# Transposes in the 64-row form through the ring of PSUM bank pairs, and two PSUM banks for z

## The chip, the cores and the metric

The kernel runs on one core of one Trainium2 chip. The metric is the device time of one execution in microseconds, as the median of several runs. TensorE (PE), VectorE (DVE), ScalarE (ACT), GpSimd (POOL) and the DMA queues run side by side and wait for each other by semaphores.

## What is computed

For 512 samples, 32 ids each pick a row of 64 numbers from 32 tables. For each of the 496 pairs of rows (p, q) the kernel forms p K q with a 64x64 matrix K of that pair. The 496 results and 16 dense inputs go through three layers.

```python
e = jnp.stack([tbl_0[ids[:, 0]], ..., tbl_31[ids[:, 31]]], axis=1)      # 512 x 32 x 64
row_idx, col_idx = np.triu_indices(32, k=1)
z = jnp.einsum('bpe,fpe,bpf->bp', e[:, row_idx, :], kernel, e[:, col_idx, :])
h = jnp.concatenate([z, dense_ctx], axis=1)
h = jnp.maximum(h @ W_top1 + b_top1, 0.0)
h = jnp.maximum(h @ W_top2 + b_top2, 0.0)
y = h @ W_top3
```

## The kernel before

The samples go in two sweeps of 256. The 32 rows of a sample are taken as 16 couples of two rows, 128 numbers. A couple of a sweep is gathered by four indirect DMAs of GpSimd (L256), samples on partitions. `transpose` (L400 to L412) turns it on TensorE, two transposes of 128x128 into the one bank `t_ps`, and `keep_couple` (L283 to L286) lets ScalarE copy the 256 columns to `x_t`. The next couple's transposes wait for that copy. From here on "couple 13" is couple number 13 (from 0) of a sweep.

The work on pairs is a list of 136 units, `UNITS`. A unit has up to two tiles of couple k with the couples before it. `contract` (L414 to L432) multiplies 64-row halves of `x_t` with `k_sb`, the upper half into one bank and the lower half into another, on the two halves of the array side by side: 8 matmul records for a full unit (two passes of float32 for each of four matmuls), 4 for a unit of one tile, 8 for a unit of diagonals. `multiply` (L342 to L380) lets VectorE multiply what stands in the two banks with `x_t` into `prod`, a ring of 16 groups of 512 columns. `sum_batch` (L434 to L451) adds up the 64 numbers of each pair for eight groups at a time: matmuls with `pick`, 32 columns wide, into strips of the one bank `z_ps`, 16 records. 64 (or 60) such groups fill a block; `keep_block` copies it to `z_sb`, and the first sums of the next block wait for that copy. There are four blocks, two in each sweep.

A unit needs a pair of banks of `y_ps`. There are three pairs, handed round in the order of a list of uses, so a use waits until the use three places before it has been read:

```python
USES = plan_uses()
SLOT = {use: i % Y_SLOTS for i, use in enumerate(USES)}
BEFORE = {use: USES[i - Y_SLOTS] for i, use in enumerate(USES) if i >= Y_SLOTS}
```

The uses are the units and the three layers of each sweep. `wait_for_banks` (L387 to L398) turns `BEFORE` into a wait: for a unit, for VectorE's product (`prod_done`). TensorE goes through the units in order: the transposes that `TRANSPOSES_AT[n]` names, the contraction of unit n, the sums in `SUMS_AFTER[n]` (three units later than their products at the least), and a layer where one is due. From couple 9 on, and in the second sweep, a couple is transposed at least two units before it is needed; couples 0 to 8 of the first sweep right before.

Eight banks of PSUM are in use: six of `y_ps`, one `z_ps`, one `t_ps`.

Of the kernel before, what the change touches and what calls it, by code (L numbers as in the profile page):

```python
# [5 lines left out]
F32 = mybir.dt.float32  # L6
# [3 lines left out]
COPY = mybir.ActivationFunctionType.Copy  # L10
RELU = mybir.ActivationFunctionType.Relu

P = 128
FEATURES, EMB, BATCH = 32, 64, 512
# [6 lines left out]
BANK = 512  # L21
STRIP = 32
# [4 lines left out]
WIDTHS = [n * P for _, n in SWEEPS]  # L27
# [57 lines left out]
def block_of(g):  # L85

    return next(n for n, b in enumerate(BLOCKS) if b.first <= g < b.first + b.groups)


def places(groups):  # L90

    last = STRIP // 2 - (BLOCK_GROUPS - groups)
    return [(c, i) for i in range(STRIP // 2) for c in range(STRIPS) if c < STRIPS - 1 or i < last]


def unit_of_group(g):

    return next(n for n, u in enumerate(UNITS) if u.col + u.size >= (g + 1) * BANK)
# [43 lines left out]
def plan_transposes():  # L142

    at = [[] for _ in UNITS]
    for s in range(len(SWEEPS)):
        need = {k: next(n for n, u in enumerate(UNITS) if u.sweep == s and u.k == k) for k in range(1, COUPLES)}
        need[0] = need[1]
        place = len(UNITS)
        for k in reversed(range(COUPLES)):
            early = need[k] if s == 0 and k < 9 else max(0, min(need[k] - 2, place - 1))  # L150
            place = early
            at[early].insert(0, (s, k))
    return at


TRANSPOSES_AT = plan_transposes()


def couples_before(s, k):

    return s * COUPLES + k


def plan_uses():

    uses = []
    for n in range(len(UNITS)):
        uses.append(("unit", n))
        if n in LAYER1_AFTER:
            uses.append(("layer1", LAYER1_AFTER[n]))  # L170
        if n in LAYER2_AFTER:
            uses.append(("layer2", LAYER2_AFTER[n]))
        if n in LAYER3_AFTER:
            uses.append(("layer3", LAYER3_AFTER[n]))
    return uses + [("layer1", LAST), ("layer2", LAST), ("layer3", LAST)]
# [7 lines that stand above are left out]
def build(nc, ids, tables, kpairs, dense_rows, w1, b1, w2, b2, w3, out):  # L183

    ctx = ExitStack()
    with ctx:
        def sb(name, shape, dt=F32):
            return ctx.enter_context(nc.sbuf_tensor(name, shape, dt))

        def sem(name):  # L190
            return ctx.enter_context(nc.semaphore(name))

        ids_sb = sb("ids_sb", [P, BTILES, FEATURES], I32)
        x_rows = sb("x_rows", [P, BTILES, FEATURES * EMB])
        ident = sb("ident", [P, P])
# [4 lines left out]
        z_sb = sb("z_sb", [P, len(BLOCKS), BANK])  # L200
# [7 lines left out]
        y_sb = sb("y_sb", [1, BATCH])  # L208

        y_ps = ctx.enter_context(nc.psum_tensor("y_ps", [P, Y_SLOTS, 2, BANK], F32))  # L210
        z_ps = ctx.enter_context(nc.psum_tensor("z_ps", [P, BANK], F32))
        t_ps = ctx.enter_context(nc.psum_tensor("t_ps", [P, BANK], F32))

        def x_of(s):

            c0, n = SWEEPS[s]
            return x_t[:, COUPLES * c0 * P:COUPLES * (c0 + n) * P].rearrange("p (k n) -> p k n", n=n * P)
# [9 lines left out]
        transposed = sem("transposed")  # L227
        x_ready = sem("x_ready")
# [3 lines left out]
        z_ready = sem("z_ready")  # L232
# [47 lines left out]
        @block.scalar  # L280
        def _(act):

            def keep_couple(s, k):  # L283

                act.wait_ge(transposed, couples_before(s, k) + 1)
                nc.scalar.activation(x_of(s)[:, k, :], t_ps[:, 0:WIDTHS[s]], COPY).then_inc(x_ready, 1)  # L286

            def keep_block(i):

                b = BLOCKS[i]  # L290
                act.wait_ge(summed, max(n for n, at in ENDS_BLOCK.items() if at == i) + 1)
                nc.scalar.activation(z_sb[0:b.rows, i, :], z_ps[0:b.rows, :], COPY).then_inc(z_ready, 1)  # L292

            def layer1(s):

                w, slot = WIDTHS[s], SLOT["layer1", s]
                act.wait_ge(weights_in, n_weights)
                for n in range(H1T):
                    if n % 2 == 0:
                        act.wait_ge(h1_sum, 2 * s + n // 2 + 1)  # L300
                    nc.scalar.activation(h1_t[:, n, 0:w], y_ps[:, slot, n // 2, n % 2 * w:(n % 2 + 1) * w], RELU,  # L301
                                         bias=b1_sb[:, n:n + 1]).then_inc(h1_ready, 1)

            def layer2(s):

                w, slot = WIDTHS[s], SLOT["layer2", s]
                for m in range(H2T):
                    act.wait_ge(h2_sum, H2T * s + m + 1)
                    nc.scalar.activation(h2_t[:, m, 0:w], y_ps[:, slot, m, 0:w], RELU,  # L309
                                         bias=b2_sb[:, m:m + 1]).then_inc(h2_ready, 1)  # L310

            def layer3(s):

                c0, w, slot = SWEEPS[s][0], WIDTHS[s], SLOT["layer3", s]
                act.wait_ge(out_sum, s + 1)
                nc.scalar.activation(y_sb[:, c0 * P:c0 * P + w], y_ps[0:1, slot, 0, 0:w], COPY).then_inc(out_ready, 1)  # L316

            for n in range(len(UNITS)):
                for s, k in TRANSPOSES_AT[n]:
                    keep_couple(s, k)  # L320
                for i in SUMS_AFTER[n]:
                    if i in ENDS_BLOCK:
                        keep_block(ENDS_BLOCK[i])
                if n in LAYER1_AFTER:
                    layer1(LAYER1_AFTER[n])
                if n in LAYER2_AFTER:
                    layer2(LAYER2_AFTER[n])
                if n in LAYER3_AFTER:
                    layer3(LAYER3_AFTER[n])
            layer1(LAST)  # L330
            layer2(LAST)
            layer3(LAST)
# [55 lines left out]
        def _(pe):  # L388

            def wait_for_banks(*use):  # L390

                kind, n = BEFORE.get(use, (None, None))
                if kind == "unit":
                    pe.wait_ge(prod_done, n + 1)
                if kind == "layer1":
                    pe.wait_ge(h1_ready, H1T * (n + 1))
                if kind == "layer2":
                    pe.wait_ge(h2_ready, H2T * (n + 1))  # L398
                if kind == "layer3":
                    pe.wait_ge(out_ready, n + 1)  # L400

            def transpose(s, k):

                c0, w = SWEEPS[s][0], SWEEPS[s][1]
                pe.wait_ge(gathered[s][k], 16 * 2 * w)
                before = couples_before(s, k)
                if before:
                    pe.wait_ge(x_ready, before)
                for c in range(w):
                    last = nc.tensor.transpose(t_ps[:, c * P:(c + 1) * P],  # L410
                                               x_rows[:, c0 + c, k * P:(k + 1) * P], ident[:, :])
                last.then_inc(transposed, 1)  # L412

            def contract(n):  # L414
# [20 lines left out]
            def sum_batch(i):  # L435

                first, end = BATCHES[i]
                b = BLOCKS[block_of(first)]
                at = places(b.groups)
                pe.wait_ge(prod_done, unit_of_group(end - 1) + 1)  # L440
                if first == b.first and block_of(first):
                    pe.wait_ge(z_ready, block_of(first))
                for g in range(first, end):
                    strip, place = at[g - b.first]
                    ends = all(c != strip for c, _ in at[g - b.first + 1:])
                    from_ = g % RING * BANK
                    last = nc.tensor.matmul(  # L447
                        z_ps[strip * STRIP:(strip + 1) * STRIP, :],
                        pick[:, STRIP - 2 - 2 * place:2 * STRIP - 2 - 2 * place], prod[:, from_:from_ + BANK],
                        start=(place == 0), stop=ends, tile_position=(0, strip * STRIP))  # L450
                last.then_inc(summed, 1)  # L451
# [134 lines left out]
```

## Time and profile before

| what | value |
|---|---|
| median of 3 runs | 253.37 us (253.35 to 253.45) |
| profiled execution, its own time | 252.79 us |
| its span, first to last instruction | 251.0 us |
| TensorE matmul busy | 222.7 us, 89% |
| VectorE busy | 152.2 us, 61% |
| ScalarE busy | 21.5 us, 9% |
| GpSimd busy (gathers) | 121.5 us, 48% |

The time of an execution is a little longer than the span. An engine's busy time is the union of its instructions. A matmul record's duration contains its way through the array, so records that follow each other overlap; the distance of their starts is the pace. "PE" in a row is the matmul, "PEld" the load of its weights. The clock that the profile shows as granted to TensorE is full in all 40 slices.

### The profile page before, as it was taken

Reading aid. Unit: us, or ns where it says so; the run is one execution under the profiler, and the core shown is the slowest. Engines: PE = TensorE matmul, PEld = TensorE weight load, DVE = VectorE, ACT = ScalarE, POOL = GpSimd, SP = SyncE. Lnnn points to the kernel's source line nnn. Section 1 sums busy time; section 2 is a strip of 40 time slices with the busy share of each in tenths; the row PEclk is TensorE's granted clock in tenths of the full one; section 3 lists DMA queues with packets and bytes.
Section 4 is the critical chain, followed back from the end, with each engine's and each line's share of the span. In section 5 each row is a group of like instructions: output and inputs, shape, how many; then the busy total and the mean of one; then the engine's idle time right before and its main releaser. Section 6 shows DMA issues by size and latency. Waiting matters only on the chain.

```text
span 251.0 us, 3968 instructions
## 1 busy us (share of the span) xinstructions
PE 222.7 (89%) x1688; PEld 137.0 (55%) x1688; DVE 152.2 (61%) x154; ACT 21.5 (9%) x51; POOL 121.5 (48%) x133
## 2 busy tenths in 40 slices
PE   0024689999999999999999999999999999999896
PEld 0003465655555655655547865565655565565484
DVE  0001275677878788788763246778877976878300
ACT  2000010000000100000101211000001000000012
POOL 5777777777777777777777777700000000000000
PEclk9999999999999999999999999999999999999999
DMA  6999811111111111111111111100000000000000
GB/s 237 402 394 397 288 26 30 26 26 29 26 30 26 29 26 26 29 26 29 26 26 29 26 26 29 26 5 4 0 3 0 3 0 0 3 0 3 0 0 0
DMA packets 6594, 14.51 MB, mean 58 GB/s; under 512 B 2721, under 2 KB 2849, under 8 KB 6322
## 3 DMA queue, kind: packets, MB, share of 16 engines
q1 hardware_dynamic: 2482, 10.07, 10.5%
q0 software_dynamic: 4096, 4.20, 8.7%
q8 instruction: 13, 0.21, 0.3%
q14 instruction: 3, 0.02, 0.0%
HBM read 14.26 MB, written 0.00 MB: 57 GB/s over the span
## 4 chain that ended last, share of the span: by engine, by line
PE 86%; POOL 6%; issue 3%; DMA 3%; ACT 0%
PE y_ps L430 49%; PE z_ps L447 24%; POOL x_rows L256 6%; PE y_ps L462 6%; PE t_ps L410 4%; PE y_ps L477 3%; DMA x_rows<-tbl_dram,ids_sb 2%; PE y_ps L488 1%; DMA ids_sb<-ids_dram 1%; ACT h_t L309 0%; ACT x_t L286 0%; ACT y_sb L316 0%
## 5 line engine op out<-in xcount | busy, mean ns | idle before, releaser
L356 DVE TENSOR_TENSOR prod<-y_ps,x_t 128x1024 f32<-128x1024 f32 (+1 forms) x122 | 134.0, 1149 | 75.1 <-PE y_ps L430 75.1
L256 POOL DMA_INDIRECT x_rows<-tbl_dram,ids_sb x128 | 121.0, 945 | 40.1 <-issue 38.7
L430 PE MATMUL y_ps<-x_t,k_sb 64*128 64x256 f32 x1024 | 130.0, 396 | 4.4 <-issue 2.6
L430 PEld LDWEIGHTS y_ps<-x_t,k_sb 64*128 64x128 f32 x1024 | 97.7, 191 | 41.6 <-issue 20.0
L447 PE MATMUL z_ps<-prod,pick 128*32 128x512 f32 x496 | 62.3, 598 | 0.0
L410 PE MATMUL t_ps<-ident,x_rows 128*128 128x128 f32 x64 | 14.9, 317 | 20.9 <-DMA x_rows<-tbl_dram,ids_sb 20.9
L447 PEld LDWEIGHTS z_ps<-prod,pick 128*32 128x32 f32 x496 | 13.9, 109 | 30.5 <-issue 24.5
L286 ACT ACTIVATE x_t<-t_ps 128x256 f32<-128x256 f32 x32 | 12.3, 384 | 173.7 <-PE t_ps L410 173.7
L410 PEld LDWEIGHTS t_ps<-ident,x_rows 128*128 128x128 f32 x64 | 6.9, 149 | 33.3 <-issue 22.8
L462 PE MATMUL y_ps<-z_sb,w_sb 128*128 128x256 f32 x64 | 14.3, 382 | 0.7 <-issue 0.7
L462 PEld LDWEIGHTS y_ps<-z_sb,w_sb 128*128 128x128 f32 x64 | 12.0, 190 | 3.5 <-issue 1.9
L378 DVE TENSOR_TENSOR prod<-y_ps,x_t 64x512 f32<-64x512 f32 x16 | 11.0, 686 | 4.0 <-PE y_ps L430 3.9
L368 DVE TENSOR_TENSOR prod<-y_ps,x_t 128x512 f32<-128x512 f32 x12 | 7.7, 684 | 2.3 <-PE y_ps L430 2.3
L477 PE MATMUL y_ps<-h_t,w_sb 128*128 128x256 f32 x32 | 7.3, 382 | 0.0
L477 PEld LDWEIGHTS y_ps<-h_t,w_sb 128*128 128x128 f32 x32 | 6.0, 190 | 1.1 <-DVE prod L356 0.3
L292 ACT ACTIVATE z_sb<-z_ps 128x512 f32<-128x512 f32 (+1 forms) x4 | 2.4, 597 | 26.9 <-PE z_ps L447 26.9
L301 ACT ACTIVATE h_t<-y_ps,b_sb 128x256 f32<-128x256 f32 x8 | 3.4, 470 | 13.7 <-PE y_ps L462 13.7
L309 ACT ACTIVATE h_t<-y_ps,b_sb 128x256 f32<-128x256 f32 x4 | 1.8, 474 | 7.3 <-PE y_ps L477 7.3
L488 PE MATMUL y_ps<-h_t,w_sb 128*1 128x256 f32 x8 | 2.0, 378 | 0.2 <-ACT h_t L309 0.2
L286 ACT ACT_TABLE_LOAD x1 | 1.3, 1283 | 0.7 <-PEq L573 0.7
L488 PEld LDWEIGHTS y_ps<-h_t,w_sb 128*1 128x1 f32 x8 | 0.5, 81 | 1.5 <-issue 0.6
L316 ACT ACTIVATE y_sb<-y_ps 1x256 f32<-1x256 f32 x2 | 0.7, 373 | 5.6 <-PE y_ps L488 5.6
(9 smaller groups left out, 1.1 us busy)
## 6 DMA issues: line engine op xcount, KB each, us to landing
k_sb<-kpairs_dram SPq DMA_DIRECT2D x3, 896.0 KB, 15.3
x_rows<-tbl_dram,ids_sb POOLq DMA_INDIRECT x128, 2.5
k_sb<-kpairs_dram SPq DMA_DIRECT2D x3, 640.0 KB, 9.2
k_sb<-kpairs_dram SPq DMA_DIRECT2D x2, 768.0 KB, 12.7
k_sb<-kpairs_dram SPq DMA_DIRECT2D x2, 512.0 KB, 5.5
k_sb<-kpairs_dram SPq DMA_DIRECT2D x1, 1024.0 KB
w_sb<-w_dram SPq DMA_DIRECT2D x1, 1024.0 KB
w_sb<-w_dram SPq DMA_DIRECT2D x1, 512.0 KB
```

What stands on the lines that cost most here:

```text
L256: nc.gpsimd.indirect_dma_start(x_rows[:, c, f * EMB:(f + 1) * EMB], None, tables[f], bass.IndirectOffsetOnAxis(ap=ids_sb[:, c, f:f + 1], a ...
L286: nc.scalar.activation(x_of(s)[:, k, :], t_ps[:, 0:WIDTHS[s]], COPY).then_inc(x_ready, 1)
L301: nc.scalar.activation(h1_t[:, n, 0:w], y_ps[:, slot, n // 2, n % 2 * w:(n % 2 + 1) * w], RELU, bias=b1_sb[:, n:n + 1]).then_inc(h1_ready, 1)
L356: nc.vector.tensor_tensor(prod[:, at:at + u.size].rearrange("p (j r n) -> p j r n", j=2, r=u.r), y_ps[:, slot, :, 0:half].rearrange("p j ( ...
L368: last = nc.vector.tensor_tensor(prod[:, from_:from_ + (b - a) * w].rearrange("p (r n) -> p r n", r=b - a), y_ps[:, slot, j, a * w:b * w]. ...
L378: last = nc.vector.tensor_tensor(prod[rows, at:at + BANK].rearrange("p (r n) -> p r n", r=u.r), y_ps[rows, slot, h, :].rearrange("p (r n) ...
L410: last = nc.tensor.transpose(t_ps[:, c * P:(c + 1) * P], x_rows[:, c0 + c, k * P:(k + 1) * P], ident[:, :])
L430: last = nc.tensor.matmul(y_ps[:, slot, bank, i * w:(i + 1) * w], k_sb[rows, at * P:(at + 1) * P], x[rows, k, :], start=True, stop=True, t ...
L447: last = nc.tensor.matmul(z_ps[strip * STRIP:(strip + 1) * STRIP, :], pick[:, STRIP - 2 - 2 * place:2 * STRIP - 2 - 2 * place], prod[:, fr ...
L462: last = nc.tensor.matmul(y_ps[:, slot, n // 2, n % 2 * w:(n % 2 + 1) * w], w1_sb[:, kind, i, n * P:(n + 1) * P], z_sb[:, sum(SWEEP_BLOCKS ...
L477: last = nc.tensor.matmul(y_ps[:, slot, m, 0:w], w2_sb[:, n, m * P:(m + 1) * P], h1_t[:, n, 0:w], start=(n == 0), stop=(n == H1T - 1))
L488: last = nc.tensor.matmul(y_ps[0:1, slot, 0, 0:w], w3_sb[:, m:m + 1], h2_t[:, m, 0:w], start=(m == 0), stop=(m == H2T - 1))
```

## The change

The couples enter the list of uses, each right before its unit. A couple is transposed in the form of the contractions: four transposes of 64 rows, the upper half of the samples' partitions into one bank of the pair, the lower half into the other, 64 columns each. ScalarE reads both banks in one instruction and puts the columns in order. `t_ps` is gone, and `z_ps` has two banks, used in turn by the blocks.

```diff
     for n in range(len(UNITS)):
+        uses += [("couple", couples_before(s, k)) for s, k in TRANSPOSES_AT[n]]
         uses.append(("unit", n))
...
-        z_ps = ctx.enter_context(nc.psum_tensor("z_ps", [P, BANK], F32))
-        t_ps = ctx.enter_context(nc.psum_tensor("t_ps", [P, BANK], F32))
+        z_ps = ctx.enter_context(nc.psum_tensor("z_ps", [P, 2, BANK], F32))
...
-                act.wait_ge(transposed, couples_before(s, k) + 1)
-                nc.scalar.activation(x_of(s)[:, k, :], t_ps[:, 0:WIDTHS[s]], COPY).then_inc(x_ready, 1)
+                n, slot = couples_before(s, k), SLOT["couple", couples_before(s, k)]
+                act.wait_ge(transposed, n + 1)
+                nc.scalar.activation(
+                    x_of(s)[:, k, :].rearrange("p (c h n) -> p c h n", h=2, n=EMB),
+                    y_ps[:, slot, :, 0:WIDTHS[s] // 2].rearrange("p h (c n) -> p c h n", n=EMB),
+                    COPY).then_inc(x_ready, 1)
...
+                if kind == "couple":
+                    pe.wait_ge(x_ready, n + 1)
...
                 pe.wait_ge(gathered[s][k], 16 * 2 * w)
-                before = couples_before(s, k)
-                if before:
-                    pe.wait_ge(x_ready, before)
+                wait_for_banks("couple", n)
                 for c in range(w):
-                    last = nc.tensor.transpose(t_ps[:, c * P:(c + 1) * P],
-                                               x_rows[:, c0 + c, k * P:(k + 1) * P], ident[:, :])
+                    for h in range(2):
+                        rows = slice(h * EMB, (h + 1) * EMB)
+                        last = nc.tensor.transpose(
+                            y_ps[:, slot, h, c * EMB:(c + 1) * EMB], x_rows[rows, c0 + c, k * P:(k + 1) * P],
+                            ident[rows, rows], tile_position=(h * EMB, 0))
...
-                if first == b.first and block_of(first):
-                    pe.wait_ge(z_ready, block_of(first))
+                if first == b.first and block_of(first) > 1:
+                    pe.wait_ge(z_ready, block_of(first) - 1)
...
-                        z_ps[strip * STRIP:(strip + 1) * STRIP, :],
+                        z_ps[strip * STRIP:(strip + 1) * STRIP, block_of(first) % 2, :],
```

No instruction of TensorE changes its place; two transposes become four, and the waits change. On TensorE, from the first unit of couple 12 (unit 39) to the sums behind unit 43, with couple 13 of the first sweep between units 42 and 43, before (each matmul of the program is one or two records of the trace):

```order
L430 MATMUL y_ps<-x_t,k_sb 128x256 [waits prod_done,x_ready,k_in7]
L430 MATMUL y_ps<-x_t,k_sb 128x256 x3
L430 MATMUL y_ps<-x_t,k_sb 128x256 [waits prod_done]
L430 MATMUL y_ps<-x_t,k_sb 128x256 x3
L430 MATMUL y_ps<-x_t,k_sb 128x256 [waits prod_done]
L430 MATMUL y_ps<-x_t,k_sb 128x256 x3
L430 MATMUL y_ps<-x_t,k_sb 128x256 [waits prod_done]
L430 MATMUL y_ps<-x_t,k_sb 128x256 x3
L410 MATMUL t_ps<-ident,x_rows 128x128 [waits x_ready,gathered0_13]
L410 MATMUL t_ps<-ident,x_rows 128x128
L430 MATMUL y_ps<-x_t,k_sb 128x256 [waits prod_done]
L430 MATMUL y_ps<-x_t,k_sb 128x256 x3
```

The couple waits for ScalarE's copy of the couple before it, and unit 43 behind it for the product of unit 40. The same place in the changed kernel:

```order
L439 MATMUL y_ps<-x_t,k_sb 128x256 [waits x_ready,k_in7]
L439 MATMUL y_ps<-x_t,k_sb 128x256 x3
L439 MATMUL y_ps<-x_t,k_sb 128x256 [waits prod_done]
L439 MATMUL y_ps<-x_t,k_sb 128x256 x3
L439 MATMUL y_ps<-x_t,k_sb 128x256 [waits prod_done]
L439 MATMUL y_ps<-x_t,k_sb 128x256 x3
L439 MATMUL y_ps<-x_t,k_sb 128x256 [waits prod_done]
L439 MATMUL y_ps<-x_t,k_sb 128x256 x3
L418 MATMUL y_ps<-ident,x_rows 128x64 [waits prod_done,gathered0_13]
L418 MATMUL y_ps<-ident,x_rows 128x64 x3
L439 MATMUL y_ps<-x_t,k_sb 128x256 [waits prod_done]
L439 MATMUL y_ps<-x_t,k_sb 128x256 x3
```

The wait for a product has moved to the couple, which takes the place in the ring that unit 43 had (the product of unit 40); unit 43 now waits for the product of unit 41, unit 44 for that of unit 42. Unit 39 waits for couple 12's copy, which it needs anyway, in place of a product.

## Rows read from the trace of the kernel before

**Rows 1.** The page's first part: busy us (share of the span) and instructions by engine.

```profile
PE 222.7 (89%) x1688; PEld 137.0 (55%) x1688; DVE 152.2 (61%) x154; ACT 21.5 (9%) x51; POOL 121.5 (48%) x133
```

**Rows 2.** The page's fourth part: the chain that ended last, by engine.

```profile
PE 86%; POOL 6%; issue 3%; DMA 3%; ACT 0%
```

**Rows 3.** Groups by line and form: count, busy us, mean ns, idle before them.

```profile
L356 DVE TENSOR_TENSOR prod<-y_ps,x_t 128x1024 f32<-128x1024 f32 x106 | 123.8, 1219 | 48.0 <-PE y_ps L430 48.0
...
L410 PE MATMUL t_ps<-ident,x_rows 128*128 128x128 f32 x64 | 14.9, 317 | 20.9 <-DMA x_rows<-tbl_dram,ids_sb 20.9
```

**Rows 4.** The chain in order of time: start us, us, engine, tile, line, records.

```profile
67.18 3.22 PE y_ps L430 x28
70.41 0.37 PE t_ps L410 x2
70.77 1.06 PE y_ps L430 x8
...
73.69 3.65 PE y_ps L430 x32
...
141.20 0.22 PE t_ps L410 x2
```

**Rows 5.** Timeline at couple 13, first sweep: start us, us, engine, line, records.

```profile
84.78 3.72 PE L430 MATMUL y_ps<-x_t,k_sb 64*128 64x256 f32 x32
...
85.96 4.62 DVE L356 TENSOR_TENSOR prod<-y_ps,x_t 128x1024 f32<-128x1024 f32 x4 [1.33 <-PE y_ps L430]
...
88.43 0.44 PE L410 MATMUL t_ps<-ident,x_rows 128*128 128x128 f32 x2
...
88.80 1.13 PE L430 MATMUL y_ps<-x_t,k_sb 64*128 64x256 f32 x8
```

**Rows 6.** Timeline at the last diagonals, unit 135: products and weight loads.

```profile
230.24 2.36 DVE L356 TENSOR_TENSOR prod<-y_ps,x_t 128x1024 f32<-128x1024 f32 x2 [0.89 <-PE y_ps L430]
231.58 0.76 PEld L430 LDWEIGHTS y_ps<-x_t,k_sb 64*128 64x128 f32 x8 [0.50 <-issue]
```

**Rows 7.** Timeline at couple 10, first sweep: products, and unit 25 behind it.

```profile
62.22 3.49 DVE L356 TENSOR_TENSOR prod<-y_ps,x_t 128x1024 f32<-128x1024 f32 x3 [1.42 <-PE y_ps L430]
...
64.19 1.13 PE L430 MATMUL y_ps<-x_t,k_sb 64*128 64x256 f32 x8
```

**Rows 8.** Timeline at couple 9, first sweep: products, and units 20 and 21.

```profile
56.13 4.66 DVE L356 TENSOR_TENSOR prod<-y_ps,x_t 128x1024 f32<-128x1024 f32 x4 [0.62 <-PE y_ps L430]
...
57.25 2.00 PE L430 MATMUL y_ps<-x_t,k_sb 64*128 64x256 f32 x16
```

**Rows 9.** Timeline at couple 12, first sweep: units 37 and 38, and products.

```profile
81.42 1.57 PE L430 MATMUL y_ps<-x_t,k_sb 64*128 64x256 f32 x12
81.52 1.81 DVE L356 TENSOR_TENSOR prod<-y_ps,x_t 128x1024 f32<-128x1024 f32 x2
```

**Rows 10.** Timeline at couple 9, second sweep: products, and units 88 and 89.

```profile
165.78 2.36 DVE L356 TENSOR_TENSOR prod<-y_ps,x_t 128x1024 f32<-128x1024 f32 x2
...
166.34 2.00 PE L430 MATMUL y_ps<-x_t,k_sb 64*128 64x256 f32 x16
```

**Rows 11.** Timeline at couple 15, first sweep: product of unit 56, and units 57 to 59.

```profile
109.56 1.23 DVE L356 TENSOR_TENSOR prod<-y_ps,x_t 128x1024 f32<-128x1024 f32 x1 [0.89 <-PE y_ps L430]
109.81 2.43 PE L430 MATMUL y_ps<-x_t,k_sb 64*128 64x256 f32 x20
```

**Rows 12.** Timeline: the first block's copy, and the next block's first sums.

```profile
84.91 0.60 ACT L292 ACTIVATE z_sb<-z_ps 128x512 f32<-128x512 f32 x1 [3.00 <-PE z_ps L447]
...
89.86 0.64 PE L447 MATMUL z_ps<-prod,pick 128*32 128x512 f32 x4
```

**Rows 13.** Timeline at couple 6, first sweep: ScalarE's copy, and the contraction behind it.

```profile
41.77 0.38 ACT L286 ACTIVATE x_t<-t_ps 128x256 f32<-128x256 f32 x1 [4.99 <-PE t_ps L410]
...
42.26 2.86 PE L430 MATMUL y_ps<-x_t,k_sb 64*128 64x256 f32 x24 [0.52 <-issue]
```

**Rows 14.** Timeline: the contractions behind the last long wait for gathers.

```profile
28.67 4.44 PE L430 MATMUL y_ps<-x_t,k_sb 64*128 64x256 f32 x20 [0.56 <-ACT x_t L286]
```

More of the change, by code:

```diff
@@ L291, in keep_block @@
                 act.wait_ge(summed, max(n for n, at in ENDS_BLOCK.items() if at == i) + 1)
-                nc.scalar.activation(z_sb[0:b.rows, i, :], z_ps[0:b.rows, :], COPY).then_inc(z_ready, 1)
+                nc.scalar.activation(z_sb[0:b.rows, i, :], z_ps[0:b.rows, i % 2, :], COPY).then_inc(z_ready, 1)
             def layer1(s):
@@ L404, in transpose @@
                 c0, w = SWEEPS[s][0], SWEEPS[s][1]
+                n, slot = couples_before(s, k), SLOT["couple", couples_before(s, k)]
                 pe.wait_ge(gathered[s][k], 16 * 2 * w)
-                before = couples_before(s, k)
-                if before:
-                    pe.wait_ge(x_ready, before)
+                wait_for_banks("couple", n)
                 for c in range(w):
-                    last = nc.tensor.transpose(t_ps[:, c * P:(c + 1) * P],
-                                               x_rows[:, c0 + c, k * P:(k + 1) * P], ident[:, :])
+                    for h in range(2):
[3 more added lines that the diff above has]
+                            ident[rows, rows], tile_position=(h * EMB, 0))
                 last.then_inc(transposed, 1)
```

## The prediction

> **What bounds the kernel now.** First read the engines' totals [rows 1]: TensorE is busy for 89% of the span, VectorE for 61%. Then the chain that ended last [rows 2]: from about 28 us to the end it is TensorE alone, so whatever TensorE does not have to do, or has to wait for, moves the end by its full length. The chain in order of time [rows 4] shows the beat: contractions (L430), now and then a pair of transposes (L410), and the sums of eight groups (L447). The third view is the timeline of TensorE and VectorE at the transposes [rows 5, 7 to 11]; there the reader should look for one thing, how far VectorE is behind TensorE at that moment.
>
> A full unit is 8 records on TensorE. 32 records take 3.72 us and 16 take 2.00 [rows 5, 8], so 8 more cost 0.86 us. VectorE needs 1.22 us for the product of that unit [rows 3], and in a row one follows the other after 1.14 us (4.62 us for four, [rows 5]). So VectorE falls behind while TensorE contracts, and catches up while TensorE sums. Three pairs of banks cover this: unit n waits for the product of unit n-3. Before the change that wait ends late at one place, the last diagonals [rows 6].
>
> **What a transpose costs today.** 28 records, the transposes and 8 records stand in the chain with 3.22 + 0.37 + 1.06 = 4.65 us [rows 4]; 36 records without a break would take 3.65 + 0.43 = 4.08 (32 records in 3.65, four more at half of 0.86). A couple therefore costs 0.57 us. Of this little is transposing: behind the first layer, which like them uses all 128 rows, the two transposes take 0.22 us [rows 4]. The rest is the way into the other form and back.
>
> **What the change removes.** In the 64-row form the two ways are gone. Four records of half as many columns remain, two and two side by side. The trace has no such record. Upper bound: four records at the contractions' pace, 4 x 0.108 = 0.43 us. Lower bound: a quarter of 0.22, 0.05 us. I take 0.16 us: 0.05 for the records and 0.11 for a weight load of the next contraction that nothing covers (8 records behind a change of form take 1.06 us where the pace gives 0.86; of the 0.20 I put about half down to that load, the rest to the way itself). So up to 0.41 us per couple, with bounds 0.14 and 0.52. If nothing else changed, 28 couples would give some 8 to 11 us.
>
> **What the change adds.** A couple now takes one of the three bank pairs. The list of uses gets the couple in front of its unit, so that unit (call it n) waits for the product of n-2 instead of n-3, and unit n+1 for that of n-1 instead of n-2. Only n+2 has it easier: it waits for ScalarE's copy of the couple. The queue behind a waiting TensorE is everything: the next contractions, and with them VectorE.
>
> Each of these waits can be read from the trace of before, since VectorE's end of n-2 does not depend on the transposes behind it. From product to the next weight load I take 0.12 us: at the one wait of this kind the product of the first of two units ends at 230.24 + 1.22 = 231.46 and the load starts at 231.58 [rows 6]. A unit n+1 that is held up also loses the hidden weight load, 0.11 us. A unit n pays that load today as well.
>
> - Couples 13 of both sweeps, behind four units in a row. The third product ends at 85.96 + 4.62 - 1.14 = 89.44, so unit 43 starts at 89.56; now it starts at 88.80 [rows 5]. Late by 0.76, twice: 1.52 us.
> - Couples 10 and 11 of both sweeps and 8 of the second, behind three or four units. 62.22 + 3.49 - 1.14 = 64.57, plus 0.12 against 64.19 [rows 7]: 0.50; the five together 2.56 (one is 0.56).
> - Couples 9 and 14 of the first sweep and 14 of the second: unit n is less late than n+1. Unit n+1 starts 0.97 us after 57.25, at 58.22 (8 records, 0.86 and the uncovered load); the second of four products ends at 56.13 + 4.66 - 2.28 = 58.51, plus 0.23 [rows 8]: 0.50, three times 1.50 us.
> - Couples 12: n is a half unit of 0.54 us, so n+1 would start at 81.96; it needs the product that ends at 81.52 + 1.22 = 82.74, plus 0.23 [rows 9]: 1.0 us; the second sweep's 0.93. Together 1.93.
> - Couple 9 of the second sweep: 165.78 + 2.36 = 168.14, plus 0.23, against 166.34 + 0.97 [rows 10]: 1.06.
> - Couples 15: 109.56 + 1.23 + 0.23 = 111.02 against 109.81 + 0.97 [rows 11]: 0.23, twice 0.46; couple 7 of the second sweep 0.1 by the same reading.
>
> Sum 9.1 us at 16 places. These starts are compared with the old starts, so what the faster transposes save there is already in it: TensorE only arrives earlier at the wait.
>
> Gains stay where no product is late: couples 4 to 8 at the start, where TensorE waits 0.52 us for ScalarE's copy [rows 13] and the copy now starts up to 0.25 us earlier (0.9 us in all, couples 5 and 8 held by the ring); 0.1 for couples 0 to 3, which wait for gathers; 0.1 for couples 0 to 2 of the second sweep, which follow so closely that each waits for a product itself; 0.25 each for couples 3 and 4 of it behind sums, where only the way back falls away; 0.1 each for 5 and 6 behind the layers. Together 1.8 us.
>
> **The second bank for z** I cost at nothing, and not by hope: ScalarE's copy of the first block ends at 84.91 + 0.60 = 85.5 us, and the first sum of the next block starts at 89.86 [rows 12]; the other blocks are as far apart. ScalarE's copy of a couple reads two banks in strides; 0.38 us [rows 13] is taken as unchanged, since it is waited for only at the start.
>
> **Sum.** +9.1 - 1.8 = +7.3 us. The profiled execution took 252.79 us (span 251.0), which gives 260.1; the median of the runs is 0.58 above it, so **260.7 us**. What moves it: the price of a transpose (gain 0.5 to 3 us instead of 1.8) and the 0.12 (0.07 to 0.17, 0.8 us on 16 places). That is 5.3 to 9.4 us; with something for places misread, 257.8 to 262.8.
>
> **Rivals.**
> *Faster: the way between the forms was the cost, and the ring has room.* Then 0.41 us fall away at the 16 places too: 16 x 0.41 + 1.8 = 8.4 us, 245.0. It decides at couple 13: VectorE would have to end the third product by 88.3 instead of 89.44, over 1 us sooner. For it speaks the 0.57 against 0.22; against it every product read above [rows 5, 7 to 10]. 6%. The Trainium skill states the rule behind this rival (TensorEngine Tiling (Array Packing), Key Properties): changing the tiling mode drains the engine. The trace agrees with that (0.37 us for transposes between contractions, 0.22 where the form stays), and by the rule alone the time would be 245.0.
> *No change* (within 0.2%, 0.5 us, about what a measurement of this kernel tells apart): the gains would have to be 7 us larger than read, or the waits as much smaller. 3%.
> *Much slower, dear transposes:* the small records change something inside TensorE and cost more than 0.57 together. At the 16 places the wait covers that, at the other 12 it shows: 12 x 0.3 = 3.6 us more, 264. 6%.
> *Much slower, the clock:* after the waits of the start 20 records take 4.44 us [rows 14], half the pace of 16 in 2.00. Were TensorE's clock to fall in the new waits, each stretch like this would cost 2 us, a dozen of them 24. Against it: behind a wait of 0.52 us 24 records take 2.86, the full pace [rows 13], and the new waits are hardly longer. 3%.
>
> **Chances.** Forecast 82%, rivals 6, 3, 6 and 3%. Faster 0.07, same 0.03, slower 0.90. The range leaves out the rivals at both ends, and a little of the forecast.
>
> **What would show it.** In the profile after, L418 has 128 records and less busy time than the 14.9 us of L410 [rows 3]; contractions show idle time before them that VectorE's products (L360) end, some 12 to 15 us in 16 to 20 places, most of 0.5 to 1 us; at couple 13 TensorE starts unit 43 right behind the third product of its run. ScalarE's z copies stand as before. If instead TensorE is without gaps, the reading of the ring is wrong; if the waits are there and the end is still below 257, the transposes saved more than I grant.

## The result, and the profile after

The changed kernel takes 259.03 us (median of 4 runs, 258.88 to 259.49); the kernel before took 253.36 us in the same comparison (4 runs, 253.32 to 253.45). The ratio is 1.0226, with a 95% interval of 1.0209 to 1.0244: slower by 5.7 us. The forecast was 260.7 us, in a range of 257.8 to 262.8, slower with a chance of 0.90.

The profiled execution took 259.49 us, with a span of 257.7. Its totals by engine, from the page's first part, and its chain by engine, from the fourth, answer to [rows 1, 2]:

```profile
PE 219.0 (85%) x1752; PEld 136.9 (53%) x1752; DVE 153.0 (59%) x154; ACT 21.5 (8%) x51; POOL 121.7 (47%) x133
...
PE 72%; DVE 9%; issue 9%; POOL 6%; DMA 3%; ACT 0%; DVEq 0%
```

TensorE has less to do than before (219.0 us instead of 222.7) and the span is longer. The chain shows where to look: it ran through TensorE for 86% of the span, now for 72%, and VectorE stands in it with 9% where it had no share. (These 9% are products at their whole length. The loss is smaller, and is read below.) The groups by line and form, with the idle time ahead of each and what ended it:

```profile
L439 PE MATMUL y_ps<-x_t,k_sb 64*128 64x256 f32 x1024 | 131.8, 397 | 13.2 <-DVE prod L360 8.3 <-issue 3.1 <-ACT x_t L287 1.1
L360 DVE TENSOR_TENSOR prod<-y_ps,x_t 128x1024 f32<-128x1024 f32 x106 | 124.4, 1218 | 51.4 <-PE y_ps L439 50.2
...
L418 PE MATMUL y_ps<-ident,x_rows 64*128 64x64 f32 x128 | 10.5, 242 | 22.6 <-DMA x_rows<-tbl_dram,ids_sb 21.9
L287 ACT ACTIVATE x_t<-y_ps 128x256 f32<-128x256 f32 x32 | 12.3, 383 | 178.1 <-PE y_ps L418 178.1
```

VectorE's product is as long as before (1218 ns, 1219 in [rows 3]), and so is ScalarE's copy (383 ns; 0.38 us in [rows 13]), though it now reads two banks in strides. The transposes are busy for 10.5 us instead of 14.9. What is new stands ahead of the contractions: 8.3 us, in 16 waits, in which TensorE has nothing in the array and VectorE's product ends the wait. The weight loads show the waits from their side, 35 of them. Of these 15 stand behind sums, where the array is still busy, as all 15 such waits (12.6 us) did before; 20 are new:

```profile
PEld y_ps L439 <- DVE prod L360: 24.4, 35, 1.0
```

At couple 13 of the first sweep the timeline answers to [rows 5]; the columns are start, length, engine, line and operation, and in brackets the idle time before it.

```profile
86.31 3.72 PE L439 MATMUL y_ps<-x_t,k_sb 64*128 64x256 f32 x32
...
87.49 3.49 DVE L360 TENSOR_TENSOR prod<-y_ps,x_t 128x1024 f32<-128x1024 f32 x3 [1.54 <-PE y_ps L439]
...
90.00 0.34 PE L418 MATMUL y_ps<-ident,x_rows 64*128 64x64 f32 x4
...
91.03 0.19 PEld L439 LDWEIGHTS y_ps<-x_t,k_sb 64*128 64x128 f32 x2 [0.84 <-DVE prod L360]
91.04 1.13 PE L439 MATMUL y_ps<-x_t,k_sb 64*128 64x256 f32 x8 [0.70 <-DVE prod L360]
```

The third product of the run ends at 87.49 + 3.49 = 90.98, and unit 43's weights are loaded at 91.03. TensorE had turned the couple by 90.3 and stood still for 0.70 us. From the first unit of the run to unit 43 it took 4.73 us, and 4.02 before (84.78 to 88.80): 0.7 us lost, where 0.76 had been forecast.

Where no product is late the new form shows what it saves. Couple 15 of the first sweep, between units 56 and 57:

```profile
111.05 1.13 PE L439 MATMUL y_ps<-x_t,k_sb 64*128 64x256 f32 x8
...
112.02 0.28 PE L418 MATMUL y_ps<-ident,x_rows 64*128 64x64 f32 x4
...
112.13 1.09 PE L439 MATMUL y_ps<-x_t,k_sb 64*128 64x256 f32 x8
...
113.51 0.70 PE L439 MATMUL y_ps<-x_t,k_sb 64*128 64x256 f32 x4 [0.29 <-DVE prod L360]
```

In the kernel before, unit 56 starts here (unit 57 at 109.81, [rows 11]):

```profile
108.38 1.14 PE L430 MATMUL y_ps<-x_t,k_sb 64*128 64x256 f32 x8
```

From unit 56 to unit 57 it is 1.08 us; before it was 1.43 (108.38 to 109.81). There is no gap on either side of the four records. But the next unit, 58, waits for the product of unit 56: it starts 1.38 us behind unit 57, where 0.97 had been enough before, and what was saved is spent again.

### The profile page after: what moved, and what is told of

Same layout as the page of the kernel before. It is cut to its first block, busy times and chain, and to the rows that moved or that the text cites. A ratio compares the mean times of both kernels' runs of the same rounds, so it can differ in the third digit from the quotient of the medians.

```text
span 257.7 us, 4094 instructions
## 1 busy us (share of the span) xinstructions
PE 219.0 (85%) x1752; PEld 136.9 (53%) x1752; DVE 153.0 (59%) x154; ACT 21.5 (8%) x51; POOL 121.7 (47%) x133
## 4 chain that ended last, share of the span: by engine, by line
PE 72%; DVE 9%; issue 9%; POOL 6%; DMA 3%; ACT 0%; DVEq 0%
PE y_ps L439 39%; PE z_ps L457 23%; DVE prod L360 9%; POOL x_rows L256 6%; PE y_ps L472 6%; PE y_ps L487 3%; DMA x_rows<-tbl_dram,ids_sb 2%; PE y_ps L418 1%; DMA ids_sb<-ids_dram 1%; PE y_ps L498 0%; DVE prod L372 0%; ACT h_t L313 0%; ACT x_t L287 0%; ACT y_sb L320 0%; DVE prod L382 0%
## 5 line engine op out<-in xcount | busy, mean ns | idle before, releaser
L439 PE MATMUL y_ps<-x_t,k_sb 64*128 64x256 f32 x1024 | 131.8, 397 | 13.2 <-DVE prod L360 8.3
L439 PEld LDWEIGHTS y_ps<-x_t,k_sb 64*128 64x128 f32 x1024 | 96.6, 191 | 50.7 <-DVE prod L360 24.4
L418 PE MATMUL y_ps<-ident,x_rows 64*128 64x64 f32 x128 | 10.5, 242 | 22.6 <-DMA x_rows<-tbl_dram,ids_sb 21.9
L287 ACT ACTIVATE x_t<-y_ps 128x256 f32<-128x256 f32 x32 | 12.3, 383 | 178.1 <-PE y_ps L418 178.1
L418 PEld LDWEIGHTS y_ps<-ident,x_rows 64*128 64x128 f32 x128 | 8.7, 146 | 31.0 <-issue 18.6
```

The source lines that it names most:

```text
L287: nc.scalar.activation(x_of(s)[:, k, :].rearrange("p (c h n) -> p c h n", h=2, n=EMB), y_ps[:, slot, :, 0:WIDTHS[s] // 2].rearrange("p h ( ...
L418: last = nc.tensor.transpose(y_ps[:, slot, h, c * EMB:(c + 1) * EMB], x_rows[rows, c0 + c, k * P:(k + 1) * P], ident[rows, rows], tile_pos ...
L439: last = nc.tensor.matmul(y_ps[:, slot, bank, i * w:(i + 1) * w], k_sb[rows, at * P:(at + 1) * P], x[rows, k, :], start=True, stop=True, t ...
```

## The experiments

Theory: the couples take places in the ring, so the units behind them wait for a product that VectorE has not ended; the new form of the transposes as such saves time. Rivals: the new transposes or the copy out of two banks cost; the second bank for z plays a part; a place in the ring costs the same wherever it is taken. The kernel before, run beside each set, took 252.79 us (13 runs, first four experiments) and 253.21 us (11 runs, last three).

**The ring alone.** The kernel before, with the couples' places in the ring and the waits that follow, and the old transposes in their own bank.

```diff
     for n in range(len(UNITS)):
+        uses += [("couple", couples_before(s, k)) for s, k in TRANSPOSES_AT[n]]
         uses.append(("unit", n))
...
+                if kind == "couple":
+                    pe.wait_ge(x_ready, n + 1)
...
                     pe.wait_ge(x_ready, before)
+                wait_for_banks("couple", before)
```

> The kernel before, with the couples in the list of uses and with the waits that follow from it; the transposes stay in the 128-row form and in their own bank, so the place in the ring is held and never written. Theory (the ring makes the products late): the delays at the 16 places stay, some 8.2 us as read in the two traces, and nothing is saved elsewhere, so 261 to 262 us, slower than the change itself. Rival 1 (the new transposes or ScalarE's reading of two banks are what costs): 253.4 us, as before. Rival 2 (half and half): about 256 us.

It took 261.74 us, a ratio of 1.034 (1.028 to 1.040). The bank pairs are held and never written, no transpose has changed, and the whole loss is there, and more. At couple 13 the timeline reads as in the changed kernel, with the old transposes:

```profile
87.59 5.95 DVE L357 TENSOR_TENSOR prod<-y_ps,x_t 128x1024 f32<-128x1024 f32 x5 [1.54 <-PE y_ps L434]
...
90.09 0.41 PE L414 MATMUL t_ps<-ident,x_rows 128*128 128x128 f32 x2
...
91.13 1.13 PE L434 MATMUL y_ps<-x_t,k_sb 64*128 64x256 f32 x8 [0.63 <-DVE prod L357]
```

So the waits cost some 8 to 9 us, and rival 1 falls. Place by place the delays are those of the changed kernel: at the 16 places of the prediction the contractions fall back by 8.28 us here and by 8.26 us there, and no single place differs by more than 0.01. Where the product ends the wait, the form of the transposes in front of it makes no difference. The changed kernel with one bank for z, run in the same comparison (next experiment), is 2.2 us faster than this one: that is what the new form saves at the places where no wait swallows it.

**One bank for z again.** The changed kernel, with the old single bank and the old wait of each block.

```diff
-        z_ps = ctx.enter_context(nc.psum_tensor("z_ps", [P, 2, BANK], F32))
+        z_ps = ctx.enter_context(nc.psum_tensor("z_ps", [P, 1, BANK], F32))
...
-                if first == b.first and block_of(first) > 1:
+                if first == b.first and block_of(first):
 
-                    pe.wait_ge(z_ready, block_of(first) - 1)
+                    pe.wait_ge(z_ready, block_of(first))
```

> The changed kernel with one bank for z instead of two and the old wait of each block's first sums. Theory: no sum waits for the copy of the block before, 259.0 us as the change, within 0.5 us. Rival (the second bank hides a wait that would have come with the new order): 1 to 2 us slower, with a wait of the sums for ScalarE at three places.

It took 259.52 us, a ratio of 1.026 (1.019 to 1.033) to the kernel before; the change has 1.0226, within this interval. The profiled executions tell it more finely: both have a span of 257.7 us, from unit 5 on each contraction starts within 0.04 us of its time in the changed kernel, and no sum waits for ScalarE. The second bank does nothing here.

**Half products, in both kernels.** VectorE multiplies only the first bank of each unit of tiles. The second half of these products is left out; the diagonals, and six units whose columns wrap round the end of `prod`, are still multiplied whole. TensorE's work is the same.

```diff
             nc.vector.memset(pick[EMB:P, STRIP - 1:STRIP], 1.0).then_inc(pick_ready, 1)
+            nc.vector.memset(prod[:, :], 0.0).then_inc(pick_zeroed, 1)
+            dve.wait_ge(pick_zeroed, 2)
...
-                            prod[:, at:at + u.size].rearrange("p (j r n) -> p j r n", j=2, r=u.r),
-                            y_ps[:, slot, :, 0:half].rearrange("p j (r n) -> p j r n", r=u.r),
-                            x[:, u.m0:u.m0 + u.r, :].unsqueeze(1).broadcast_to([P, 2, u.r, w]),
+                            prod[:, at:at + half].rearrange("p (r n) -> p r n", r=u.r),
+                            y_ps[:, slot, 0, 0:half].rearrange("p (r n) -> p r n", r=u.r),
+                            x[:, u.m0:u.m0 + u.r, :],
```

> The kernel before, with VectorE multiplying only the first bank of each full unit (prod is zeroed once at the start, the second half of a unit's columns is left out of the product), so that a product takes about 0.69 us instead of 1.22. It leaves out half of the pairs' products. TensorE's work is the same. Both theories: TensorE waited for no product but the last one, so 253 us, at most 0.5 us less.

> The changed kernel with the same half products. Theory (the loss is waits for products, the form itself saves): the waits vanish and what the form saves shows at all couples, 0.35 us at each of some 16 and 0.1 to 0.25 at the others, 5 to 6 us in all: 247 to 248 us, faster than half_before. Rival (the new transposes or the copy cost): slower than half_before, as the change is slower than before, 256 to 259 us.

The kernel before took 252.72 us with half products (0.999 of it with whole ones, 0.996 to 1.003): it hardly waited for VectorE. In the traces only the last diagonals gain by it, 0.3 us. The changed kernel took 247.33 us, a ratio of 0.976 (0.969 to 0.982) to the kernel before with whole products. With VectorE all but out of the way the change is 5.4 us faster, not 5.7 slower. In its profile, the contractions' group and then the timeline at couple 13:

```profile
L441 PE MATMUL y_ps<-x_t,k_sb 64*128 64x256 f32 x1024 | 131.0, 399 | 5.3 <-issue 3.7 <-ACT x_t L287 0.6 <-DVE prod L362 0.5
...
88.29 0.69 DVE L362 TENSOR_TENSOR prod<-y_ps,x_t 128x512 f32<-128x512 f32 x1 [0.17 <-PE y_ps L441]
...
88.94 0.28 PE L420 MATMUL y_ps<-ident,x_rows 64*128 64x64 f32 x4
...
89.06 1.11 PE L441 MATMUL y_ps<-x_t,k_sb 64*128 64x256 f32 x8
```

The third product ends at 88.98, in time, and the contraction follows the transposes 0.12 us behind their start. This is the other side of the ring-alone run: one has the waits without the saving, the other the saving with little left of the waits (0.5 us in this row, instead of 8.3).

**The couples behind the sums.** If a place in the ring hurts only where VectorE is behind, it should be taken where VectorE has just caught up. In the changed kernel each couple from number 8 on, and all of the second sweep, goes to the last unit behind a batch of sums ahead of its need.

```diff
-        need[0] = need[1]
-        place = len(UNITS)
-        for k in reversed(range(COUPLES)):
-            early = need[k] if s == 0 and k < 9 else max(0, min(need[k] - 2, place - 1))
-            place = early
-            at[early].insert(0, (s, k))
+        need[0] = need[1]
+        for k in range(COUPLES):
+            early = need[k] if s == 0 and k < 8 else max(
+                n for n in range(1, need[k]) if SUMS_AFTER[n - 1])
+            at[early].append((s, k))
```

> The changed kernel, with each couple from number 8 on (and all of the second sweep) moved to the last unit behind a batch of sums that lies ahead of its need. Behind sums VectorE has caught up. Theory (a couple hurts only where VectorE is behind): nearly all waits of the ring go, the form's saving of about 0.25 us per couple stays, 248 to 250 us, faster than before. Rival (a place in the ring costs about the same wherever it is taken): 258 to 260 us.

It took 248.02 us (6 runs, 247.91 to 248.13), a ratio of 0.980 (0.977 to 0.983). The contractions' group in its profile has lost the wait for products (8.3 us in the changed kernel):

```profile
L438 PE MATMUL y_ps<-x_t,k_sb 64*128 64x256 f32 x1024 | 129.0, 397 | 4.7 <-issue 3.1 <-ACT x_t L286 0.7 <-DVE prod L371 0.2
```

**Control: the kernel before with the couples at the same places.** The same edit in the kernel before.

> Control: the kernel before (128-row form, own bank, no ring) with the couples at the same new places. Theory: the places alone bring nothing; where two couples now stand at one unit the second waits for ScalarE's copy of the first, so 255 to 257 us. Rival (the places alone are what helps): below 253.

It took 255.47 us, a ratio of 1.009 (1.006 to 1.012). The places alone bring no gain: where two couples meet at one unit the second waits for the one bank, in the waits of its profile:

```profile
PE t_ps L409 <- ACT x_t L285: 3.5, 6, 0.7
```

These six waits, 3.5 us, are more than the 2.3 us by which the kernel is slower, so at the other couples the new places save something in the old form too; by that difference, about 1 us in all. The ring is of use: it lets two couples follow each other. It has to be entered where it has room.

**Couples placed one by one.** The changed kernel with a table of places: behind sums or near the layers, some a little earlier. (The places were chosen by hand, from the waits read place by place.)

```diff
+PLACES = ((0, 0, 1, 2, 5, 7, 10, 13, 17, 22, 22, 31, 35, 44, 48, 56),
+          (60, 64, 64, 68, 70, 71, 73, 77, 81, 85, 90, 99, 103, 112, 116, 124))
...
+        for k in range(COUPLES):
+            at[PLACES[s][k]].append((s, k))
```

> The changed kernel with each couple at a place chosen by hand from the waits read place by place: behind sums or in the stretch of the layers, no two at one unit where that could be avoided, a little earlier for some. Theory: 245 to 247 us, the best of all. Rival as for behind_sums: 258 to 260 us.

It took 245.50 us (6 runs, 244.59 to 247.16), a ratio of 0.970 (0.967 to 0.974), the best of all and as forecast. What is left of idle time before its contractions:

```profile
L438 PE MATMUL y_ps<-x_t,k_sb 64*128 64x256 f32 x1024 | 125.9, 392 | 4.6 <-issue 2.6 <-ACT x_t L286 1.1 <-DVE prod L371 0.2
```

Three kernels with the same transposes, the same copies and the same ring: 259.0, 248.0 and 245.5 us. They differ by where in TensorE's stream the couples stand; of the last 2.5 us, though, most may be a faster start (last section). The kernel before was not run with these hand-picked places, so how much of this gain it would share is not shown.

## Why the prediction was right

The direction, the size and the mechanism held. Term by term, the shift of the contractions' starts between the two profiled traces, each place against the stretch before it:

| term of the sum | forecast us | in the traces us |
|---|---|---|
| couples 13, two | +1.52 | +1.39 |
| couples 10 and 11, and 8 of the second sweep, five | +2.56 | +2.22 |
| couples 9, 14 and 14 | +1.50 | +1.29 |
| couples 12, two | +1.93 | +1.97 |
| couple 9 of the second sweep | +1.06 | +0.99 |
| couples 15, two; couple 7 of the second sweep | +0.56 | +0.40 |
| first couples, 0 to 8 | -1.0 | -0.83 |
| couples 0 to 2, second sweep | -0.1 | -0.04 |
| couples 3 to 6, second sweep | -0.7 | -0.69 |
| sum | +7.3 | +6.7 |

- **What bounds the kernel.** Right: less TensorE work and a longer span, because what TensorE waits for moves the end.
- **The waits** at 16 places came where they were read. Their price was sized a little high, by one step: "From product to the next weight load I take 0.12 us". At couple 13 it is 0.05 (90.98 to 91.03), and so it is at every one of the new waits. The row that the 0.12 came from is a unit with one more wait to pass (its couple's copy, after the product), and the bounds 0.07 to 0.17 left out the true value on the low side. 16 x 0.07 = 1.1 us is more than the whole difference of 0.9 between forecast and traces at these places.
- **The price of a transpose**, 0.16 us with bounds 0.05 and 0.43: at couple 15 the interval of units 56 and 57 is 0.35 us shorter, and unit 57 itself 0.04 (1.09 instead of 1.13 us for 8 records): 0.39 saved, of the forecast 0.41. The records follow the contractions without a gap.
- **The second bank for z** at nothing: shown by the run with one bank.
- **The faster rival** needed VectorE out of the way. With half products it came true in its direction, by 5.4 us; forecast for it were 8.4, since it counted 0.41 at each of 16 places, 6.6 us. Between the traces of the two half-product kernels these places save 3.5 us: eleven of them 0.36 to 0.38 each and one 0.24, but at couples 11 and 12 of the first sweep and 9 and 12 of the second a product still comes late, and they save nothing or lose (at couple 12 of the first sweep 0.49, where unit 37 waits for unit 35, one of the six that are multiplied whole). That run's profiled start was also late (below).
- **The drain between tiling modes.** Between contractions a couple cost 0.57 us in the 128-row form and some 0.18 in the 64-row form. The Trainium skill states (TensorEngine Tiling (Array Packing), Key Properties) that changing the tiling mode drains TensorE. The traces agree, and the rule alone gives the wrong sign here.
- **The sign to look for** was sized too high on the matmuls' side: "some 12 to 15 us in 16 to 20 places" is 8.3 us in 16 waits before the matmuls, where the array is empty. Before the weight loads it is 11.8 us more than before (24.4 and 12.6), in 20 new waits.
- **The dear transposes and the clock** did not come: the records are 242 ns long on average, and behind the new waits the contractions run at the full pace (8 records in 1.13 us).
- The sum was made between profiled executions (252.79 and 259.49, 6.7 us apart); the medians lie 5.7 apart, since the profiled execution of after is the longest of its four and that of before lies below its median. So the forecast of the median missed by 1.7 us, of which 0.6 is the sum and the rest this.

## What to carry to other kernels

Before a user joins a ring of buffers, read for each of its places when the buffer one turn nearer comes free: the last reader's end against the next writer's start, both from the trace before the change. A ring of three with one more user is a ring of two for the work around it, and that costs where the reader is behind and nothing where it has just caught up. So when a change saves work and loses time, move it within the stream before giving it up: here the same edit is 5.7 us slower or 7.7 us faster than the kernel before.

## What was not expected of the hardware

TensorE's pace at the start differs between executions, though the pages show the granted clock as full throughout. Behind the last long wait for gathers 20 records run at half the pace [rows 14]. In the traces of before, after and the placed kernel the next 16 records have the full pace (2.00 us from 34.00, 33.92 and 33.38); in the half-product run of the changed kernel, and in the kernel with its couples behind the sums, these too run at half:

```profile
33.90 3.79 PE L441 MATMUL y_ps<-x_t,k_sb 64*128 64x256 f32 x16 [0.52 <-issue]
```

That is 1.8 us. The record of the clock in the traces fits it: its first entry, the full clock, begins at 32.78 us in before, 33.09 in after, 32.42 in the placed kernel and 37.84 in the kernel with the couples behind the sums, each time where the pace doubles. Ahead of that entry the record is empty, and the pages count empty time as full clock (for the half-product run the whole record is empty). So the half pace would be the lower of the two levels, 1.2 GHz in place of 2.4, and the full slices of the kernel before tell nothing of its first 33 us.

The half-product run of the changed kernel has two pairs of times 1.8 us apart (246.36 and 246.50; 248.16 and 248.31), of which the profiled one, with the late start, is in the upper. The six runs with the couples behind the sums lie within 0.2 us of each other, so some 1.8 of the 2.5 us between it and the placed kernel would be this start, if all six began as the profiled one did; only one execution of each kernel has a trace. What decides when the pace doubles stays open.
